# New per-engine orders, PSUM banks and scatter pacing in the mamba stage of a fused mamba + mixture-of-experts kernel

## What was changed

All four engines' orders of one mamba iteration are written anew (what PE issues first, which batch each part belongs to), and the products are given other PSUM banks: for example the in-projection of z goes to banks 0 and 5 instead of 2 and 3, the out-projection to bank 1 instead of 6. The semaphores are finer, one for each product. The sum over the four squared tiles moves from one DVE reduction to two POOL additions. The scatters of a batch start one iteration later (LATE 7, was 6) and go at most ten an iteration (PACE) instead of twelve; from iteration 16 on twelve an iteration are sent, and what is left at the end of the loop, 52, is sent behind it. EARLY goes from 6 to 13: thirteen shared units are done while the mamba pipeline drains, six of them in the loop (SIDE) and seven behind it, and three are left for the combine stage, with up to four batches combined for each unit. The excerpt shows the constants, POOL's order, the first part of PE's order and the end of PE's loop; DVE and ACT are rewritten in the same manner.

```diff
-LATE = 6
+LATE = 7
+PACE = 10
 NONE = -3.0e38
 GONE = -3.2e38
-DRAINED = 5
-EARLY = 6
-AHEAD = 2
+DRAINED = 6
+EARLY = 13
 EPS = 1e-5
...
-SIDE = {(18, 0): (None, 0), (18, 1): (0, 1), (19, 0): (1, None), (19, 1): (None, 2), (20, 0): (2, 3), (20, 1): (3, 4),
-        (21, 0): (4, None)}
+SIDE = {(17, 1): (None, 0), (18, 0): (0, 1), (18, 1): (1, 2), (19, 0): (2, 3), (19, 1): (3, 4), (20, 0): (4, 5), (20, 1): (5, None)}
...
-            if u < EARLY:
-                return (0, 1 if u < DRAINED else 4, 7, 5)
+            if u < DRAINED:
+                return (2, 7, 4, 6)
             return (3 * (u % 2), 3 * (u % 2) + 1, 3 * (u % 2) + 2, 6 + u % 2)
...
-            got = [min(AHEAD * (k + 1), EARLY + k, NB) for k in range(NB - EARLY + 1)]
+            got = [min(-(-NB * (k + 1) // (NB - EARLY + 1)), EARLY + k, NB) for k in range(NB - EARLY + 1)]
...
-                return max(0, min(4 * (n - 5), 5 * (n - LATE), 4 * NB))
+                steady, drain = min(n, NB - 1) - LATE, max(0, n - NB + 1)
+                return max(0, min(PACE * steady + 12 * drain, 12 * NB))
+
+            def scatter(q):
+
+                f, k = q // 12, q % 12
+                if q == 0:
+                    pool.wait_ge(st_x, NE * 16)
+                if k == 0:
+                    need(pool, "a_hx", f)
+                    need(pool, "a_plB", f)
+                pool.indirect_dma_start(
+                    x_rows, bass.IndirectOffsetOnAxis(ap=slot_i[f % HRING][:, k:k + 1], axis=0),
+                    hx[f % HRING][:, k // TOPK, :], None, bounds_check=XROWS - 1, oob_is_err=False
+                ).then_inc(sc_x[f % HRING], 16)
 
             def scatter_slots(n, place):
 
-                for q in range(sent(n - 1) + place, sent(n) if place == 4 else min(sent(n), sent(n - 1) + place + 1)):
-                    f, part = q // 4, q % 4
-                    if q == 0:
-                        pool.wait_ge(st_x, NE * 16)
-                    if part == 0:
-                        need(pool, "d_hn", f)
-                        need(pool, "p_slot", f)
-                    for k in range(part * 3, part * 3 + 3):
-                        pool.indirect_dma_start(
-                            x_rows, bass.IndirectOffsetOnAxis(ap=slot_i[f % HRING][:, k:k + 1], axis=0),
-                            hx[f % HRING][:, k // TOPK, :], None, bounds_check=XROWS - 1, oob_is_err=False
-                        ).then_inc(sc_x[f % HRING], 16)
-
-            def rows(i, n, b, d):
...
+                first, end = sent(n - 1) + 2 * place, sent(n)
+                for q in range(first, end if place == 4 else min(end, first + 2)):
+                    scatter(q)
+
+            def mamba(n):
+                scatter_slots(n, 0)
+                b = batch(n, 0)
+                if b is not None:
+                    need(pool, "a_nm", b)
+                    pool.tensor_tensor(a_rs[:], a_ve[:], neghalf[:], ALU.pow).then_inc(S["a_nr"], 1)
+                    need(pool, "a_nr", b, 1)
+                    pool.tensor_tensor(a_nb[:], a_nm[:], a_rs[:], ALU.mult).then_inc(S["a_nr"], 1)
+                scatter_slots(n, 1)
+                b = batch(n, 3)
+                if b is not None:
+                    need(pool, "a_o2", b)
+                    pool.tensor_tensor(b_rst[:], b_ve[:], neghalf[:], ALU.pow).then_inc(S["a_br"], 1)
+                    need(pool, "a_br", b, 1)
+                    pool.tensor_tensor(c_all[:, bass.ts(b, TPB)], b_mv[:, :, 0], b_rst[:], ALU.mult).then_inc(S["a_br"], 1)
+                b = batch(n, 2)
+                if b is not None:
+                    need(pool, "a_yd1", b)
+                    pool.tensor_tensor(yg[:, 2:4, :].rearrange("p k l -> p (k l)"), yg[:, 2:4, :].rearrange("p k l -> p (k l)"),
+                                       zs[b % 2][:, 2:4, :].rearrange("p k l -> p (k l)"), ALU.mult).then_inc(S["a_yg1"], 1)
+                    need(pool, "a_yd0", b)
+                    pool.tensor_tensor(yg[:, 0:2, :].rearrange("p k l -> p (k l)"), yg[:, 0:2, :].rearrange("p k l -> p (k l)"),
+                                       zs[b % 2][:, 0:2, :].rearrange("p k l -> p (k l)"), ALU.mult).then_inc(S["a_yg0"], 1)
+                scatter_slots(n, 2)
+                b = batch(n, 3)
+                if b is not None:
+                    need(pool, "a_hx", b - 1)
+                    need(pool, "a_hm", b)
+                    pool.tensor_tensor(h_rst[:], h_ve[:], neghalf[:], ALU.pow).then_inc(S["a_hr"], 1)
+                    need(pool, "a_hr", b, 1)
+                    pool.tensor_tensor(h_nb[:], h_nm[:], h_rst[:], ALU.mult).then_inc(S["a_hr"], 1)
+                b = batch(n, 2)
+                if b is not None:
+                    need(pool, "a_sq", b)
+                    pool.tensor_tensor(sq[:, 0:2, :].rearrange("p k l -> p (k l)"), sq[:, 0:2, :].rearrange("p k l -> p (k l)"),
+                                       sq[:, 2:4, :].rearrange("p k l -> p (k l)"), ALU.add).then_inc(S["a_sqs"], 1)
+                    need(pool, "a_sqs", b, 1)
+                    pool.tensor_tensor(sqs[:], sq[:, 0, :], sq[:, 1, :], ALU.add).then_inc(S["a_sqs"], 1)
+                scatter_slots(n, 3)
+                scatter_slots(n, 4)
+                b = batch(n, 1)
+                if b is not None:
+                    need(pool, "a_Gm", b)
+                    need(pool, "a_exp3", b)
+                    need(pool, "a_exp2", b)
+                    pool.tensor_tensor(M0[:, NH // 2:, :], M0[:, NH // 2:, :], Gm[:, None, 0:SEQ].to_broadcast([P, NH // 2, SEQ]),
+                                       ALU.mult).then_inc(S["a_MB"], 1)
+
+            for n in range(21):
+                mamba(n)
+            for q in range(sent(20), 12 * NB):
+                scatter(q)
...
+            def mamba(n):
+                b = batch(n, 1)
+                if b is not None:
+                    need(pe, "a_xs1", b - 1)
+                    project(1, bank[4]).then_inc(S["a_xbc1_ps"], 1)
+                    if b == 0:
+                        need(pe, "a_dtx", b)
+                    need(pe, "a_exp4", b - 1)
+                    project(2, bank[2]).then_inc(S["a_xbc2_ps"], 1)
+                b = batch(n, 2)
+                if b is not None:
+                    need(pe, "a_conv0", b + 1)
+                    cum_to_first(1, bank[7]).then_inc(S["a_dec1_ps"], 1)
+                b = batch(n, 3)
+                if b is not None:
+                    if b == 15:
+                        need(pe, "a_yg1", b)
+                    if b == 15:
+                        need(pe, "a_x1", b - 1)
+                    if b == 15:
+                        need(pe, "a_yg0", b)
+                    need(pe, "a_Gm", b + 1)
                     for k in range(XT):
-                        last = within(k)
-                        if k % 2:
-                            last.then_inc(S["d_y_ps"], 1)
-                if b:
-                    B = xbc[b[2]]
-                    need(pe, "a_act", b[0], 1)
-                    need(pe, "a_dt", b[0])
-                    need(pe, "b_exp", b[0] - 1)
-                    mm(bank[4][:, 0:SEQ], B[:, CB, 0:P], B[:, CC, :])
-                    mm(bank[4][:, SEQ:SEQ + P], B[:, CB, P:2 * P], B[:, CC, P:2 * P])
-                    cum = bank[4][:, 384:384 + TPB * NH].rearrange("p (t h) -> p t h", t=TPB)
-                    mm(cum, tri[:], dA3[b[2]][:, :, 0, 0:NH], True, False)
-                    mm(cum[:, 1, :], ones[:], dA3[b[2]][:, 0, 0, 0:NH], False, True).then_inc(S["b_G_ps"], 1)
-                    sums = [dA3[b[2]][:, t].rearrange("p r l -> p (r l)")[:, 0:PR] for t in range(TPB)]
-                    mm(bank[0][0:PR, 0:P], sums[0], tri[:])
-                    mm(bank[0][0:PR, P:SEQ], sums[1], tri[:], True, False)
-                    mm(bank[0][0:PR, P:SEQ], sums[0], ones[:], False, True).then_inc(S["b_cumT_ps"], 1)
-                if a:
-                    need(pe, "a_xT", a[0])
-                    need(pe, "a_conv", a[0] - 1)
-                    project(a, 0, bank[7])
-                if c:
-                    need(pe, "d_hn", c[0])
-                    need(pe, "a_z", c[0] + 2)
-                    need(pe, "b_xs", c[0] + 1)
-                    transposed(bank[2], hx[c[0] % HRING]).then_inc(S["c_hT_ps"], 1)
-                if p:
-                    need(pe, "c_top", p[0])
-                    need(pe, "p_slot", p[0] - 1)
-                    need(pe, "a_z", p[0] + 3)
-                    need(pe, "b_xs", p[0] + 2)
+                        last = mm(bank[1][:, bass.ts(0, DM)], yg[:, k, bass.ts(0, P)], wo[:, k, :], k == 0, k == XT - 1)
+                    last.then_inc(S["a_out0_ps"], 1)
+                    for k in range(XT):
+                        last = mm(bank[1][:, bass.ts(1, DM)], yg[:, k, bass.ts(1, P)], wo[:, k, :], k == 0, k == XT - 1)
+                    last.then_inc(S["a_out1_ps"], 1)
+                side(n, 0)
+                b = batch(n, 3)
+                if b is not None:
```

(21 more changed lines are left out.)

## What the kernel has to compute

```python
x = x + layernorm(mamba(layernorm(x)))      # x: 16 batches x 256 tokens x 256
x = x + layernorm(moe(layernorm(x)))        # 64 experts, top 6 of 64, capacity 768
# mamba: in_proj (256 -> z 512, xBC 768, dt 8), causal conv of 4 taps + silu,
#   Y = (C B^T * decay_h) X per head (8 heads of 64) + D x, y = Y * silu(z),
#   rms norm, out_proj (512 -> 256)
# moe: softmax scores, top 6 experts with normalised weights,
#   y[token] += w * down_e(silu(gate_e x) * up_e x)   (width 176)
#   + shared expert: down(silu(gate x) * up x)        (width 352), every token
```

## Where the time went without the edit

| what | value |
|---|---|
| measured time, median of 3 | 1290.2 us (1289.91 to 1294.08) |
| profiled execution: time, span | 1285.92 us, 1284.2 us |
| mean granted TensorE clock | 0.946 |
| PE busy | 1098.0 us (85%) |
| DVE busy | 653.9 us (51%) |
| ACT busy | 549.0 us (43%) |
| POOL busy | 735.5 us (57%) |
| last scatter of `x_rows` starts | 613.7 us |
| first sum of the combine stage | 1190.18 us |

### One profiled run, no edit

The page is one execution under the profiler, slowest core; times in us unless marked ns, Lnnn a source line. Parts: engine busy times, 40 slices in busy tenths (PEclk is TensorE's granted clock), DMA queues, the critical chain, the costliest instruction groups (busy, mean ns, idle before and its releaser), DMA issues.

```text
span 1284.2 us, 22817 instructions
## 1 busy us (share of the span) xinstructions
PE 1098.0 (85%) x5697; PEld 831.6 (65%) x5698; DVE 653.9 (51%) x1877; ACT 549.0 (43%) x1179; POOL 735.5 (57%) x666
## 2 busy tenths in 40 slices
PE   3888778777777878788799999998999999998886
PEld 3667666666666666577566666666656667666665
DVE  3567667777777776551332333433333333431664
ACT  2767665665566665533232333332322333331332
POOL 3122227766666665777164677666483775766543
PEclk9899998998999999789898999999998999998998
DMA  9999997211111111123496999897886998985542
GB/s 335 415 415 415 415 371 257 78 72 62 68 62 63 62 57 68 70 100 129 144 203 136 197 210 230 194 209 157 198 176 159 186 248 163 226 189 66 157 147 89
DMA packets 136452, 231.14 MB, mean 180 GB/s; under 512 B 14880, under 2 KB 113312, under 8 KB 136224
## 3 DMA queue, kind: packets, MB, share of 16 engines
q1 hardware_dynamic: 94528, 168.88, 38.9%
q0 software_dynamic: 41824, 61.21, 24.3%
HBM read 91.58 MB, written 138.44 MB: 179 GB/s over the span
## 4 chain that ended last, share of the span: by engine, by line
PE 37%; issue 6%; POOL 3%; DMA 3%; DVE 2%; DVEq 1%; ACT 0%; POOLq 0%; ACTq 0%; SPq 0%
PE bank L660 23%; PE bank L917 6%; PE bank L922 4%; PE bank L663 4%; DMA y_rows<-eo,rowid 2%; POOL y_rows L605 1%; POOL c_rs L648 1%; POOL x_rows L538 1%; DVE cacc L1518 1%; POOL rest L640 0%; DVE c_st L1238 0%; DMA y_rows<-t_out,t_row 0%; DVEq L332 0%; DMA xg<-x_rows 0%; DVE xgT L1460 0%
## 5 line engine op out<-in xcount | busy, mean ns | idle before, releaser
L605 POOL DMA_INDIRECT y_rows<-eo,rowid x220 | 340.9, 1550 | 213.8 <-issue 101.7
L660 PE MATMUL bank<-xgT,we_all 128*128 128x384 f32 (+1 forms) x1104 | 301.3, 428 | 4.6 <-DVE xgT L1460 1.9
L660 PEld LDWEIGHTS bank<-xgT,we_all 128*128 128x128 f32 x1104 | 178.0, 190 | 96.2 <-issue 10.5
L538 POOL DMA_INDIRECT x_rows<-hx,slot_i x192 | 198.3, 1033 | 66.8 <-issue 65.9
L660 PE MATMUL bank<-xT,win 128*128 128x256 f32 x640 | 174.3, 426 | 27.1 <-ACT xT L1063 25.2
L660 PEld LDWEIGHTS bank<-xT,win 128*128 128x128 f32 x640 | 132.9, 214 | 51.3 <-ACT xT L1063 29.3
L1263 DVE SCALAR_TENSOR_TENSOR acc<-bank,convp,acc 128x253 f32<-128x253 f32 (+2 forms) x288 | 116.3, 473 | 28.2 <-ACT acc L1054 28.0
L1469 DVE TENSOR_TENSOR hid<-sg,bank 128x512 f32<-128x512 f32 x64 | 44.0, 687 | 165.3 <-PE bank L660 165.3
L1180 ACT ACTIVATE eo<-bank,wrow 128x256 f32<-128x256 f32 x128 | 53.6, 470 | 135.7 <-PE bank L922 115.1
L917 PE MATMUL bank<-we_all,hid 128*128 128x256 f32 x440 | 106.5, 382 | 2.1 <-DVE eo L1490 2.1
L917 PEld LDWEIGHTS bank<-we_all,hid 128*128 128x128 f32 x440 | 84.1, 191 | 28.2 <-issue 2.5
(11 more groups left out here) (194 smaller groups left out, 1744.8 us busy)
## 6 DMA issues: line engine op xcount, KB each, us to landing
x_rows<-we_all SPq DMA_DIRECT2D x64, 963.0 KB, 25.4
xg<-x_rows SPq DMA_DIRECT2D x64, 481.5 KB, 4.6
we_all<-in_we SPq DMA_DIRECT2D x64, 368.0 KB
y_rows<-we_all SPq DMA_DIRECT2D x2, 4864.0 KB, 43.6
we_all<-in_we SPq DMA_DIRECT2D x64, 128.0 KB
yb<-y_rows SPq DMA_DIRECT2D x32, 256.0 KB, 3.0
we<-in_we SPq DMA_DIRECT2D x128, 48.0 KB
xg<-x_rows SPq DMA_DIRECT2D x28, 160.5 KB, 4.1
```

The source lines that it names most:

```text
L538: pool.indirect_dma_start(x_rows, bass.IndirectOffsetOnAxis(ap=slot_i[f % HRING][:, k:k + 1], axis=0), hx[f % HRING][:, k // TOPK, :], Non ...
L605: pool.indirect_dma_start(y_rows[par], bass.IndirectOffsetOnAxis(ap=idx[:, j:j + 1], axis=0), src[:, j, :], None, bounds_check=YROWS - 1, ...
L660: return nc.tensor.matmul(out, lhsT, rhs, start=first, stop=last)
```

## Forecast, written ahead of the run

The prediction took fixed-order waits to bound the mamba stage, then POOL's scatters the experts' start. From 1290 us it took 14 for experts beginning earlier and 9 in the combine stage: 1267 us, 8 times in 10 between 1240 and 1294.

## Measured

Change in run time: -6.5%.

The changed kernel takes 1205.72 us (median of 4 runs, 1204.16 to 1210.49) where the kernel before took 1290.06 us (median of 4, 1286.71 to 1294.08): ratio 0.9351, 95% interval 0.9314 to 0.9389.

The account below looks back on a forecast made before the run.

Parts of the forecast that it names:

- waits were the thing to win: Mamba stage: no engine is full, some 7 us of a 31.35 us batch are waits between engines in a fixed order.
- The size of the batch: Mamba stage: most waits go, so a batch takes 27.3 us, 4 us less over 15 batches, 60 us.
- The postponed scatters give 51 us back: End of mamba stage: 112 scatters left at batch 15 instead of 72, 40 more on POOL, costing 51 us.
- The work moved from DVE to POOL: Mamba stage: the new orders take the reduction of the squares from DVE and give POOL two adds; no separate gain stated.
- The combine stage: Last stage: with three shared units left instead of ten, 16 batches at 5.1 us, 82 plus 3 instead of 94: 9 less.
- The shared units in the drain: Behind the mamba loop: PE's seven more shared units, about 8 us each, just fit beside the scatters.
- The experts don't change: Expert stage, between mamba and combine stages: its time stays the same, so it adds nothing to the forecast sum.

## Looking back

### Why the prediction was wrong

**The cause of the outcome.** The kernel went from 1290.06 to 1205.72 us because the waits in the mamba stage were nearly all removed: a batch takes 23.82 us instead of 31.35. Over nine batches PE's waits on other engines fell from 59.0 to 10.6 us and DVE's from 64.1 to 2.5, and their busy shares rose from 79 and 75% to 95 and 96%. Both halves of the change, orders and banks, bear on it. Moving four transposes of PE back to just ahead of their use made a batch of the changed kernel 2.53 us longer and the kernel 44 us slower (1249.8 us); sending two groups of decays through one bank again made it 1.77 us longer and the kernel 36 us slower (1241.96 us); and in the kernel before, moving four small matmuls alone behind the next group of decays made it 0.86 us shorter and the kernel 21 us faster (1272.87 beside 1293.98 us). These single moves are parts of the 7.5 us a batch and need not add up to it. What the finer semaphores and the new orders of DVE and ACT bring by themselves wasn't tried.

**The direction, and that waits were the thing to win: right.** The prediction read some 7 us of waits a batch between engines of which none was full, and forecast a faster kernel, at 1267 us. Of the 61 us between that and the measured time, 46 had come by the experts' start (603 forecast, 557.5 measured), 9 are in the expert stage, 1 goes the other way in the combine stage, and the rest is that the two profiled executions lie 75 us apart where the medians lie 84.

**The size of the batch: the step that failed.** It forecast 27.3 us a batch and so batch 15 at 428 us; it came at 375.6. It let the new orders remove 4 us of some 7 us of waits, and no row supported stopping there; 7.5 us went. The trace of before had a better bound in it, the work of the two busiest engines. DVE had 212 us in nine batches, 23.5 us each, and the batch came down to within 0.3 us of that. So close a hit is partly luck: 1.9 of the 23.5 us, the reduction, moved to POOL, and in both kernels some us of DVE's busy time are standing behind POOL (in the kernel before an operation on 128x2 values took 0.16 us at the least and 2.46 beside POOL's product). PE had 24.7 us, but part of that was clock: its in-projection matmuls took 439 ns on average in the stretch that waited, at a granted clock of 0.92, and 387 ns after, at 0.98. In the changed kernel with the reduction back on DVE the granted clock was 1.00, the 2.4 GHz level, over nine batches, and PE's work 22.5 us each. In the kernel before, whose PE paused several times a batch, the granted clock of a batch lay between 0.84 and 0.96 from 206.8 us on; in the changed one it was 1.00 in most. (The Trainium skill, TensorE: Matmul & The Clock Gate, Part 1, describes a gate with two levels that follows the engine's recent activity. The traces agree: the matmuls of xT with the weights take 379 ns in the median and up to 797, about twice that, and the granted clock was 0.68 over the 5.4 us behind two waits of PE at 476.6 us of the kernel before and 1.00 over the same matmuls in the changed one.) How much of those 2 us of PE's is cause and how much is effect of the shorter waits was not separated.

**"The postponed scatters give 51 us back": the number nearly right, the reason wrong.** The prediction took 112 scatters as left when batch 15 is begun, 143 us, then 17 us of POOL's other work and 15 us of waits. With the true batch that sum, 375.6 + 143 + 17 + 15 = 551 us, is 7 us from the measured 557.5; in the trace 118 were left, 46 more than the 72 of before, and six scatters are about those 7 us. The 113 us won at batch 15 did shrink to 59 at the experts' start. But nothing was given back by postponing: with twelve scatters an iteration instead of ten (and one shared unit behind the loop), 16 fewer were left for the drain, batch 15 came 21 us later, and the last scatter started at nearly the same time, 553.8 us instead of 556.3; the kernel took 1210.68 us. With ten scatters an iteration and the same one unit it was 1207.51 us. The limit is POOL's total. From its first scatter, which came at 193.4 us before and 185.6 after, to the end of its last:

| POOL, us | before | after |
|---|---|---|
| stretch | 421.3 | 370.2 |
| busy | 288.4 | 298.7 |
| gaps before scatters (issue) | 65.9 | 53.2 |
| the rest, waits | 67.0 | 18.3 |

The 59 us are 7.8 from the earlier first scatter, 48.7 from POOL's waits and 12.7 from the gaps, less 10.3 of more busy time. So the short batches are worth to the kernel mainly what they take out of POOL's waits, and little more is to be had there: 352 of 370 us are POOL's instructions and gaps. What is left is to take work off POOL: with the two additions of squares back on DVE the stretch was 8 us shorter.

**The work moved from DVE to POOL** was named by the prediction among what the new orders do for DVE. It was no relief: with the reduction back on DVE the kernel took 1205.13 us and a batch 23.60 us. DVE's 1.9 us reduction weighs about as much as the time that DVE stands longer behind POOL when the sum is done there: 0.8 us in its product M, 1.1 in the conversion of slot_i and 0.5 in the product into hx.

**The combine stage: the size right, the reason half wrong.** 9 us less were forecast and 7.8 measured (97.2 to 89.4). It was put down to three shared units there instead of ten. With nine units there (one shared unit behind the mamba loop, not seven) the stage took 89.7 us and the kernel 1207.51, so the number of units is worth nothing; what remains as the difference from the kernel before is how the batches are dealt out over them, which wasn't tried alone.

**The shared units in the drain** fit under the scatters, as forecast: with six of them taken out the experts began at 559.0 us instead of 557.5, and PE idled for 60 us.

**"The experts don't change": off by 8.6 us, and not settled.** The stage has the same code and took 570.5 us before and 561.9 after; it took 562 to 563 us in the five other variants of the changed kernel, and 567.3 in the kernel before with four small matmuls moved. PE's busy time in it fell from 548.9 to 544.2 us, with a granted clock of 0.97 and 0.98. The two traces drift apart along the stage, from 59 us at its start to 67.6 at its end, and no single line accounts for it.

### What to carry to other kernels

Where several engines run fixed orders against one another and none is full, take the largest busy time per iteration as the estimate of what a new order can reach, not some share of the waits (here DVE's 23.5 us and PE's 24.7, for a measured 23.82); PE's shrinks when its pauses go and the granted clock rises with it, and DVE's and POOL's contain what they stand behind each other. Then add up what each engine must do from the first moment it may to the next stage's start: here one queue of 192 scatters made POOL's sum the limit, so that neither the pacing of the scatters nor the work hidden under them was worth anything that the runs could show. A bank that two products share is a wait between engines as much as a place in the order is.

### What the runs showed of the hardware

- DVE stands still while POOL runs an elementwise operation, if its own has certain forms: the product M (128x1024, two operands in SBUF) took 1212 ns without it and 3197 ns beside POOL's product, the conversion of slot_i (128x12) 165 ns alone and 1270 ns beside POOL's addition, while the taps of the convolution, with one operand in PSUM, kept to 469 to 474 ns in the kernel before, the changed one and the one with the reduction back on DVE. (The Trainium skill, GPSIMD Engine Reference, section Key points, names DVE instructions with two SBUF inputs or in a 2-port mode as those that contend; the 1212 and 3197 ns agree with the first.) Such time is counted as DVE's busy time, so DVE's 96% is partly standing behind POOL.
- It goes the other way too, and is counted as POOL's busy time: in each of the two kernels nine of the 192 scatters took over 1.3 us, up to 2.05, and each of the nine overlaps one of DVE's products of 128x1024.
- Apart from those, an indirect scatter of 128 rows occupies POOL for 0.97 us in the median, with 0.30 us to the next, 1.28 us in all, in the loop as in the drain.
- The same 16 in-projection matmuls took 5.38 us right after two waits of PE for DVE, 2.6 and 1.3 us (476.6 us of the kernel before, granted clock 0.68), and 3.62 us in the changed kernel's unbroken stream (359.3 us, granted clock 1.00).
